# Destination stage: rows scaled on ScalarE, gram correction as a difference of two grams

**Trace summary.** The page is one execution under the profiler, slowest core; times in us unless marked ns, Lnnn a source line. Parts: engine busy times, 40 slices in busy tenths (PEclk is TensorE's granted clock), DMA queues, the critical chain, the costliest instruction groups (busy, mean ns, idle before and its releaser), DMA issues. The chain is left out here.

```text
span 1460.7 us, 22809 instructions
## 1 busy us (share of the span) xinstructions
PE 1019.9 (70%) x6901; PEld 828.2 (57%) x6901; DVE 1181.7 (81%) x1329; ACT 708.0 (48%) x1643; POOL 994.0 (68%) x1054
## 2 busy tenths in 40 slices
PE   1766666774011113547999999999997999888972
PEld 1666655553011112445777777777776677776761
DVE  4999997888998888985788888888887587877780
ACT  2888886553244442112555555555553444445430
POOL 4777777677877777777777777777700076767675
PEclk9999999898555555555999999999999799999895
DMA  5888888996971113463466666666754445455420
GB/s 141 265 286 284 287 284 269 251 257 220 410 309 50 50 51 122 147 215 94 158 201 198 209 234 222 220 224 228 233 193 136 138 146 169 146 159 163 141 73 16
DMA packets 147790, 277.50 MB, mean 190 GB/s; under 512 B 51192, under 2 KB 81246, under 8 KB 147614
## 3 DMA queue, kind: packets, MB, share of 16 engines
q1 hardware_dynamic: 113022, 227.04, 46.2%
q0 software_dynamic: 34720, 49.90, 12.7%
HBM read 156.42 MB, written 121.97 MB: 191 GB/s over the span
## 5 line engine op out<-in xcount | busy, mean ns | idle before, releaser
L851 PEld LDWEIGHTS psum<-w_sb,yb 128*128 128x128 f32 x2352 | 285.5, 198 | 85.7 <-issue 77.3
L457 POOL DMA_INDIRECT out_dram<-reg_m,put_idx x196 | 196.7, 1003 | 189.1 <-issue 165.7
L851 PE MATMUL psum<-w_sb,yb 128*128 128x64 f32 x2352 | 298.1, 281 | 22.8 <-DVE x1b L1445 16.4
L1043 ACT ACTIVATE yb<-psum,vecs 128x1024 f32<-128x1024 f32 (+1 forms) x154 | 179.2, 1163 | 145.1 <-PE psum L813 144.3
L414 POOL DMA_INDIRECT gb<-in_x_dram,dst_idx x196 | 200.7, 1024 | 61.9 <-issue 61.9
L440 POOL DMA_INDIRECT agg_tab<-reg_m,put_idx x196 | 196.5, 1003 | 62.4 <-issue 62.4
L414 POOL DMA_INDIRECT gb<-in_x_dram,src_idx x196 | 185.5, 946 | 73.5 <-issue 59.4
L414 POOL DMA_INDIRECT gb<-agg_tab,src_idx x196 | 185.4, 946 | 60.9 <-issue 59.4
L716 PE MATMUL psum<-hb 128*128 128x129 f32 x784 | 104.4, 288 | 80.9 <-DVE hb L1171 80.8
L716 PEld LDWEIGHTS psum<-hb 128*128 128x128 f32 x784 | 95.0, 197 | 92.2 <-DVE hb L1171 80.3
L884 PE MATMUL psum<-wa_blk,h1t 128*128 128x128 f32 x980 | 145.1, 280 | 0.0
(11 more groups left out here) (189 smaller groups left out, 2103.6 us busy)
## 6 DMA issues: line engine op xcount, KB each, us to landing
reg_a<-in_x_dram SPq DMA_DIRECT2D x98, 512.0 KB
ht_node<-reg_m SPq DMA_DIRECT2D x49, 512.0 KB, 3.3
reg_a<-ht_node SPq DMA_DIRECT2D x49, 512.0 KB
agg_tab<-zeros SPq DMA_DIRECT2D x50, 500.0 KB, 9.3
out_dram<-reg_a SPq DMA_DIRECT2D x48, 512.0 KB, 3.1
xb<-x_src SPq DMA_DIRECT2D x28, 448.0 KB, 4.3
xb<-x_dst SPq DMA_DIRECT2D x28, 448.0 KB, 3.9
x_src<-gb POOLq DMA_DIRECT2D x14, 448.0 KB
```

The source lines that it names most:

```text
L457: e.indirect_dma_start(out, bass.IndirectOffsetOnAxis(ap=put_idx[:, tile_cols(c, t)], axis=0), dest_x1[c % 4][:, t * D:(t + 1) * D], None, ...
L851: mm = e.matmul(w_bank(ch, u)[:, (2 * j + a) * D:(2 * j + a + 1) * D], yb[u][:, (a * 4 + j) * P:(a * 4 + j + 1) * P], w2_sb[:, :], start=T ...
L1043: e.activation(yb[u][:, :].rearrange("p (a q) -> p a q", a=2)[:, :, 0:n * P], ps_z[:, :, 0:n * P], ACT.Relu, bias=shift_c, scale=scale_c). ...
```

**Timings so far.**

| What | Value |
|---|---|
| median of three executions | 1459.33 us |
| the profiled execution | 1462.46 us, span 1460.7 us |
| PE / DVE / ACT / POOL busy over the span | 70% / 81% / 48% / 68% |
| 575 to 655 us (80 us): PE / DVE / ACT busy | 39.23 / 72.48 / 13.82 us, granted clock 0.52 |
| 600 to 640 us (40 us): PE / DVE busy | 18.89 / 37.13 us, granted clock 0.50 |
| 200 to 220 us (20 us): PE / DVE busy | 11.90 / 19.21 us, granted clock 1.00 |
| L716, gram of 128 x 128 by 128 x 129, over the 49 node chunks | 784 records, 104.4 us busy |
| L945, ScalarE's square of 128 x 64 with a sum | 392, 94.3 us busy, mean 241 ns |
| last gather of GpSimd ends / first stage that reads it | 1061 us / 1131 us |

**Computes.**

```python
# x: 100000 x 64 float32; src, dst: 25000 edges, sorted by dst; W1: 64 x 128
def _layernorm(x, axis=-1, eps=1e-05):
    m = jnp.mean(x, axis=axis, keepdims=True)
    v = jnp.var(x, axis=axis, keepdims=True)
    return (x - m) / jnp.sqrt(v + eps)

# layer 0, with h = relu(layernorm(x)) as its x
msg = jax.nn.relu(x[src] + edge_attr @ W_edge) + EPS_MSG
max_per = jax.ops.segment_max(msg, dst, num_segments=N)
exp_s = jnp.exp(msg - max_per[dst])
sum_per = jax.ops.segment_sum(exp_s, dst, num_segments=N)
alpha = exp_s / (sum_per[dst] + EPS_SOFTMAX)
agg = jax.ops.segment_sum(msg * alpha, dst, num_segments=N)
out = agg + x
h = out @ W1
mu = jnp.mean(h, axis=0)
var = jnp.mean((h - mu) ** 2, axis=0)
h = (h - mu) * jax.lax.rsqrt(var + BN_EPS) * gamma + beta
return jax.nn.relu(h) @ W2
# then x = x + that, and layer 1: relu(concat(h, mean of neighbours) @ W + b), added to x again
```

**Modification.** ScalarE now makes h: 14 activations of 128 x 64 per chunk, each with the reciprocal root of its row as the scale. VectorE's scaling of the chunk and its 2h + agg are gone. TensorE takes the gram of h alone into a second PSUM bank (`gram_dest`), VectorE then adds agg in place (`sum_dest`, one step later than before), and TensorE takes the gram of h + agg into the bank that holds the gram over all nodes (`gram_sum`). VectorE subtracts the first from the second ahead of the statistics.

```diff
--- before.py
+++ after.py
@@ -176,6 +176,7 @@
         (gamma_c, beta_c, mean_c, ex2_c, m2_c, var_c, std_c, rs_c, scale_c, mscale_c, shift_c, sum_c,
          norm_eps, soft_eps) = (vecs[:, n:n + 1] for n in range(14))
         gram_sb = sb("gram_sb", [P, P])
+        gram_dst = sb("gram_dst", [P, P + 1])
         gram_w = sb("gram_w", [P, H])
         links = sb("links", [P, 16])
         edge_max, link_both, link_up, link_row = (links[:, n:n + 1] for n in range(4))
@@ -218,7 +219,6 @@
 
         ea = hin
         ea_t = yb
-        vb = [x1b[s][:, 0:EJ * (P + 1)].rearrange("p (j q) -> p j q", q=P + 1) for s in range(2)]
         agg_t = yb
         raw = [reg_m[:, n * 2 * P:(n + 1) * 2 * P].bitcast(I32) for n in range(3)]
         flt = [reg_m[:, (n + 3) * 2 * P:(n + 4) * 2 * P] for n in range(6)]
@@ -245,6 +245,7 @@
         ps_mean, ps_rstd = ([psum[:, 4, (2 * s + n) * BT:(2 * s + n + 1) * BT] for s in range(2)] for n in range(2))
         ps_mean2, ps_rstd2 = ([psum[:, 0, (2 * s + n) * BT:(2 * s + n + 1) * BT] for s in range(2)] for n in range(2))
         ps_link = psum[:, 4, 256:258]
+        ps_gd = psum[:, 6, 0:P + 1]
         ps_msg = [ps_z, psum[:, 5:7, :]]
         ps_msg_flat = [m.rearrange("p a b -> p (a b)") for m in ps_msg]
         ps_exp = ps_msg_flat[0][:, 0:W]
@@ -269,9 +270,9 @@
         ln_sum, ln_squared, ln_ssq, ln_std, ln_rstd, ln_h, ht_turned, ht_copied = \
             (sem(n) for n in ("ln_sum", "ln_squared", "ln_ssq", "ln_std", "ln_rstd", "ln_h", "ht_turned",
                               "ht_copied"))
-        ea_in, v_used = (sem2(n) for n in ("ea_in", "v_used"))
-        ea_turned, ea_copied, msg_made, run_made, edges_set, v_made = \
-            (sem(n) for n in ("ea_turned", "ea_copied", "msg_made", "run_made", "edges_set", "v_made"))
+        ea_in, h_taken, s_taken = (sem2(n) for n in ("ea_in", "h_taken", "s_taken"))
+        ea_turned, ea_copied, msg_made, run_made, edges_set, dest_h = \
+            (sem(n) for n in ("ea_turned", "ea_copied", "msg_made", "run_made", "edges_set", "dest_h"))
 
         max_made, link_ps, max_linked, arg_made, exp_made, weighted, e_summed, a_summed = \
             (sem(n) for n in ("max_made", "link_ps", "max_linked", "arg_made", "exp_made", "weighted",
@@ -282,6 +283,7 @@
         stat, stat_mid, stat_ps, stat_std, bn_ready = \
             (sem(n) for n in ("stat", "stat_mid", "stat_ps", "stat_std", "bn_ready"))
 
+        gram_step = sem("gram_step")
         dest_summed, agg2_in = sem("dest_summed"), sem2("agg2_in")
         first_in, bias_in = sem4("first_in"), sem("bias_in")
         node_in, out_stored, patched = sem4("node_in"), sem4("out_stored"), sem4("patched")
@@ -678,7 +680,7 @@
                 if at(-1) and at(0) is None:
                     for s in range(2):
                         e.wait_ge(h_out[s], 16 * EC)
-                        e.wait_ge(v_used[s], EC // 2)
+                        e.wait_ge(s_taken[s], EC // 2)
                     e.wait_ge(inv_put, 32)
                     for c in range(2):
                         load2(Chunk(SECONDS, 2, 0, c))
@@ -818,14 +820,25 @@
 
                 if ch.c == EC - 1:
                     hidden_product(Chunk(NODES, 4, 0, 0), 0)
-                e.wait_ge(v_made, ch.c + 1)
+                e.wait_ge(dest_h, ch.c + 1)
                 for j in range(EJ):
-                    mm = e.matmul(ps_g[:, 0:P + 1], reg_m[:, ch.c * W + j * P:ch.c * W + (j + 1) * P], vb[ch.s][:, j, :],
+                    mm = e.matmul(ps_gd, hb[ch.s][:, j, 0:P], hb[ch.s][:, j, :], start=(ch.c == 0 and j == 0),
+                                  stop=False, skip_group_check=True)
+                mm.then_inc(h_taken[ch.s], 1)
+
+            def gram_sum(ch):
+
+                e.wait_ge(dest_summed, ch.c + 1)
+                for j in range(EJ):
+                    mm = e.matmul(ps_g[:, 0:P + 1], hb[ch.s][:, j, 0:P], hb[ch.s][:, j, :],
                                   start=False, stop=False, skip_group_check=True)
-                mm.then_inc(v_used[ch.s], 1)
-
-            for c in range(EC):
-                gram_dest(Chunk(EDGES, 2, 0, c))
+                mm.then_inc(s_taken[ch.s], 1)
+
+            for c in range(EC + 1):
+                if c < EC:
+                    gram_dest(Chunk(EDGES, 2, 0, c))
+                if c:
+                    gram_sum(Chunk(EDGES, 2, 0, c - 1))
 
 
             e.wait_ge(cnt_step, 4)
@@ -1016,11 +1029,23 @@
             e.wait_ge(msg_made, EC)
             run_flat(EDGES, soften, lag=1)
 
+            def scale_dest(ch):
+
+                e.wait_ge(ln_rstd, ch.g + 1)
+                e.wait_ge(h_out[ch.s], (ch.w + EC // 2) * 16)
+                wait_past(e, s_taken[ch.s], ch.w)
+                for t in range(ET):
+                    act = e.activation(hb[ch.s][:, t // 2, (t % 2) * D:(t % 2 + 1) * D],
+                                       xc[ch.s][:, t * D:(t + 1) * D], ACT.Relu, scale=st[ch.s][:, 3, t:t + 1])
+                act.then_inc(dest_h, 1)
+
             def first_dests(at):
                 if at(-1):
                     root(at(-1))
                 if at(0):
                     square(at(0))
+                if at(-1):
+                    scale_dest(at(-1))
 
             run(e, DESTS, first_dests, lag=1)
 
@@ -1308,49 +1333,48 @@
             run(e, EDGES, soften, lag=3)
 
 
-            for s in range(2):
-                e.memset(vb[s][:, :, P:P + 1], 1.0).then_inc(edges_set, 1)
-
             e.wait_ge(agg_rows, EC)
 
-            def agg_pairs(ch):
-                return reg_m[:, cols(ch)].rearrange("p (j q) -> p j q", q=2 * D)
-
-            def gram_input(ch):
-
-                e.wait_ge(ln_h, ch.g + 1)
-                wait_past(e, v_used[ch.s], ch.w)
-                e.wait_ge(edges_set, 3)
-                e.scalar_tensor_tensor(out=vb[ch.s][:, :, 0:P], in0=hb[ch.s][:, 0:EJ, 0:P], scalar=2.0,
-                                       in1=agg_pairs(ch), op0=ALU.mult, op1=ALU.add).then_inc(v_made, 1)
+            def invert_dest(ch):
+                e.wait_ge(ln_std, ch.g + 1)
+                e.reciprocal(st[ch.s][:, 3, 0:ch.tiles], st[ch.s][:, 2, 0:ch.tiles]).then_inc(ln_rstd, 1)
+
+            def centre_dest(ch):
+
+                wait_past(e, dest_h, ch.c - 1)
+                centre(ch)
 
             def sum_dest(ch):
 
-                e.wait_ge(v_made, ch.c + 1)
+                e.wait_ge(h_taken[ch.s], ch.w + 1)
                 h = hb[ch.s][:, 0:EJ, 0:P]
-                e.tensor_tensor(h, h, agg_pairs(ch), ALU.add).then_inc(dest_summed, 1)
+                e.tensor_tensor(h, h, reg_m[:, cols(ch)].rearrange("p (j q) -> p j q", q=2 * D), ALU.add)\
+                    .then_inc(dest_summed, 1)
 
             def first_dests(at):
-                now, ago = at(0), at(-1)
+                now, ago, old = at(0), at(-1), at(-2)
                 if now:
                     row_sum(now)
                 if ago:
                     square_sum(ago)
                 if now:
-                    centre(now)
+                    centre_dest(now)
                 if ago:
-                    invert(ago)
-                    norm(ago)
-                    gram_input(ago)
-                    sum_dest(ago)
-
-            run(e, DESTS, first_dests, lag=1)
+                    invert_dest(ago)
+                if old:
+                    sum_dest(old)
+
+            run(e, DESTS, first_dests, lag=2)
 
 
             for s in range(2):
-                e.wait_ge(v_used[s], EC // 2)
-            e.tensor_tensor(gram_sb[:, :], ps_g[:, 0:P], blocks[:, :], ALU.mult).then_inc(stat, 1)
-            e.tensor_copy(sum_c, ps_g[:, P:P + 1]).then_inc(stat, 1)
+                e.wait_ge(s_taken[s], EC // 2)
+            e.tensor_copy(gram_dst[:, :], ps_gd).then_inc(gram_step, 1)
+            e.wait_ge(gram_step, 1)
+            e.tensor_tensor(gram_sb[:, :], ps_g[:, 0:P], gram_dst[:, 0:P], ALU.subtract).then_inc(gram_step, 1)
+            e.wait_ge(gram_step, 2)
+            e.tensor_tensor(gram_sb[:, :], gram_sb[:, :], blocks[:, :], ALU.mult).then_inc(stat, 1)
+            e.tensor_tensor(sum_c, ps_g[:, P:P + 1], gram_dst[:, P:P + 1], ALU.subtract).then_inc(stat, 1)
 
             def run_of(a, start):
                 return e.tensor_tensor_scan(passed[0:HT, a, 1:P + 1], ones_row[0:HT, :], goes_on[0:HT, a, :], start,
```

**Outcome.** Slower: a run takes 2.7% more time than it did.

The changed kernel took 1499.52 us, the median of four executions (1496.04 to 1505.18); the kernel before, in the same comparison, 1459.14 us (1455.25 to 1462.85). The ratio is 1.0274, with a 95% interval from 1.0242 to 1.0307: 2.7% slower. The profiled execution took 1499.34 us, with a span of 1497.6 us.

The account below looks back on a forecast made before the run. In the destination stage VectorE, which sets the pace, was to wait for each chunk's load. The kernel before, 1459 us, plus 32 for eleven chunks and 4 for the stage's end and start gave 1495 us, range 1475 to 1510.

Parts of the forecast that it names:

- late load: Destination stage: the load of chunk c+1 waits behind a store whose sum comes a step later; eleven chunks pay, 32 us.
- The price of a chunk: Destination stage: 1.1 us to the load's issue, 4.3 to landing, 4.4 of VectorE passes: 9.8 us in place of 6.9.
- The second loop: Destination stage: scaling waits for an earlier gram of h + agg; 9 to 10 us at clock 0.50, hardly adding.
- The end and the start of the stage: Destination stage: end longer by one gram, one sum and two subtractions, start by little; 4 us together.
- Nothing gives it back: After the destination stage: statistics wait for the last gram, the node stage for them; no time regained.
- What ScalarE's part costs: Destination stage: ScalarE's 14 more activations a chunk take at most 14 x 0.24 = 3.4 us; scaling 2.2 to 3.4 us.
- The case against it: Destination stage: loads land early enough, TensorE gets 2.4 GHz; chunk 6.1 us, kernel 1448 us; chance of faster 0.05.

**Why the prediction was right.**

It said 1495 us, with a range of 1475 to 1510; measured were 1499.52.

**The main cause is the late load.** The change makes the sum h + agg a step later, as VectorE's last work of a step, and SyncE issues the load of the next chunk only behind the store that waits for that sum. VectorE's next pass needs that load. It waited 64.1 us for it in the changed kernel, 2.1 us in the kernel before. Moving the load ahead of the store, and nothing else, brought 24 of the 40 us back (1475.24 us); pushing the load behind the newer store in the kernel before, and nothing else, cost 65 us (1525.55 us).

**The price of a chunk** was forecast as 9.8 us in place of 6.9: 1.1 us to the load's issue, 4.3 us to landing, 4.4 us of passes. The trace has 9.60 us on average (nine chunks from the second sum to the eleventh), and in a chunk of 9.66 us they were 1.1, 4.4 and 4.2 us. Between the row sums of the fourth and of the last chunk the stage became 29.7 us longer (70.8 to 100.5 us). The last of these loads cost 9.9 us in place of 5.4, for it was issued behind two loads for the node stage; the sum had no term for that.

**The second loop** (scaling, two grams one after the other, and the scaled buffer free only then) was said to hardly add to the first. For the whole chunk that held: with only TensorE's order changed, so that the gram of h + agg comes ahead of the gram of the next h, the kernel took 1500.78 us. But that is so because the first hid it. With the load alone moved ahead of the store, ScalarE waited 30.4 us for the gram of h + agg, and changing TensorE's order as well brought another 23 us (1475.24 to 1452.34). "The load alone is the cause" would thus be wrong too: of the 47 us that both repairs bring, half need both.

**The end and the start of the stage** are the term that was mis-sized: 4 us were forecast. From the last row sums to the statistics it took 23.9 us in place of 12.9, 11 us more. Up to the row sums of the fourth chunk it took 19.5 us in place of 15.3, 4.2 us more, of which 2.9 are the first of the eleven loads, already in the sum. That leaves 12 us where 4 stood. The end holds no load wait but the second loop in full: scaling of the last chunk could start only at 688.00, when the gram of h + agg of the chunk two before it was done, and its sum only at 694.81. With only TensorE's order changed, the end took 19.0 us.

**"Nothing gives it back"** did not hold in the two profiled executions: what follows the stage was 5.3 us shorter, and the stage started 2.8 us earlier. Whether the change did that is open. In all six profiled executions the part behind the stage took 799.6 to 805.2 us, and 805.2 in the changed kernel with both orders changed, so it does not go by the change itself; the stage started at 553.2 to 556.9 us. In the spans, then, the loads cost 33 us (32 forecast), the start and the end of the stage 12 (4 forecast), and 8 came off outside the stage (none forecast). Two errors of 8 us against each other are part of why the total came within 5 us, and that part is luck; the medians are 40.4 us apart, the spans 36.9.

**What ScalarE's part costs.** It was put at 2.2 to 3.4 us a chunk, the lower end without a row behind it, and is 3.43: 14 activations of 332 ns each that start 239 ns apart. The 0.24 us of the forecast was the mean length of another activation of the same size, ScalarE's square of 128 x 64 (241 ns), and not a distance between two starts; that it fits the 239 ns is luck. The Trainium skill, "ScalarE: Activation LUTs", section "What ACT_TABLE_LOAD costs", gives an activation with immediate operands as 186 ns + 0.833 ns an element, about 93 ns more for each operand that is a column of one value per partition, and an overlap of about 93 ns between neighbours. By that page one of 64 elements with such a scale would be about 332 ns, and start about 239 ns after the one before, an estimate with which this trace agrees (332 and 239 ns).

**The case against it** was 1448 us, if the loads were in time and TensorE was granted 2.4 GHz. Neither held in the changed kernel, but both came when the load was moved ahead of the store and the gram of h + agg ahead of the gram of the next h: the granted clock was 1.00 from 575 to 635 us, and the kernel took 1452.34 us. That is near 1448 partly by luck, for a chunk took 5.5 us where 6.1 were reckoned, and the longer end of the stage was not in that sum. The idea of the change is sound (ratio to the kernel before 0.9938, 0.9918 to 0.9957); the order of its work in two queues cost 47 us.

**What to carry to other kernels.**

When a change moves the producer of a store, look at what stands behind that store in the issuing queue: a load there inherits the wait. Here the load had about one step in hand, the store's producer moved by one step, and the whole time from issue to landing came onto the path. After moving work between engines, write down every loop that returns to the same buffer, with its length; of two loops of nearly equal length the longer hides the other, and repairing one shows nothing or only part of the gain. Test them one at a time and together: here TensorE's order alone gave 0 us, the load alone 24, both 47.

**What the runs showed of the hardware.**

Before the change TensorE was busy 39.23 of 80 us and was granted 0.52 of its clock. With the load moved ahead of the store and the gram of h + agg ahead of the gram of the next h it was busy 39.83 of 60 us and was granted all of it, and the gram of seven matmuls took 1.83 us in place of 3.38. In between, with the load alone moved, the same gram took 3.3 us in one chunk and 1.8 us in another, and chunks of 6.9 us stood beside chunks of 9.7; the granted clock was 0.85, where the changed kernel had 0.70. So taking one wait away can also shorten the loop that is left: of the 24 us that this edit brought, about 7 go with shorter grams, an estimate from the lengths of the loops. TensorE's pauses were 3.5 us at each chunk there and 3.5 to 5.6 us in the changed kernel. Short pauses alone don't account for the clock, for the kernel before had 3.5 us too, between single grams, and was granted 0.52. No run separates the length of the pauses from that of the work between them.
